# Layer 3 of a graph network: the chain from scores to probabilities turned by one group of slots

## The edit

In layer 3 (NC == 2) each step of the chain stands one group earlier. `score` is done for chunk c+2 behind group 2 of chunk c, `largest` for chunk c+1 ahead of group 0, `carries` behind group 0, `shift` behind group 1. TensorE's turns move with them, and its picks of own scores from groups 1 and 2 to groups 0 and 1. The turn of the scores has one more wait, on the probabilities of the chunk before. The score of chunk 1 and the one-hots of chunk 2 are made ahead of the loop. The branches for chunks of 32 slots, which no layer uses, go.

```diff
-    AT = (3, 4, 5, 6) if CS == 32 else (-1, 0, 1, 2)
+    AT = (2, -1, 0, 1) if NC == 2 else (-1, 0, 1, 2)
+    AHEAD_BY = (2, 1, 1, 1) if NC == 2 else (1, 1, 1, 1)
+    PICK_AT = (0, 1) if NC == 2 else (1, 2)
     LATE = (NC == 2, NC == 2, NC == 2, False)
...
             def turn_scores(c):
                 pe.wait_ge(S["scored"].sem, S["scored"].at(c + 1))
+                if AHEAD_BY[0] == 2 and c >= 1:
+                    pe.wait_ge(S["probs"].sem, S["probs"].at(c))
...
             for turn in turns[1:]:
                 turn(0)
+            if AHEAD_BY[0] == 2:
+                turn_scores(1)
...
-                    if c + 1 < NCH:
-                        for k, turn in enumerate(turns):
-                            if AT[k] == i - 1 and not LATE[k]:
-                                turn(c + 1)
+                    for k, turn in enumerate(turns):
+                        if c + AHEAD_BY[k] < NCH and AT[k] == i - 1 and not LATE[k]:
+                            turn(c + AHEAD_BY[k])
...
-                    elif c + 2 < NCH and i in (1, 2) and 8 * (i - 1) < chunks[c + 2][1]:
-                        pick_own(c + 2, 8, 8 * (i - 1))
+                    if c + 2 < NCH and i in PICK_AT and 8 * PICK_AT.index(i) < chunks[c + 2][1]:
+                        pick_own(c + 2, 8, 8 * PICK_AT.index(i))
...
             def chain(c, at):
-                if c < NCH:
-                    for k, step in enumerate(steps_of):
-                        if AT[k] == at:
-                            step(c)
-                            if CS == 16 and k == 0 and c + 1 < NCH:
-                                onehots(c + 1)
+                for k, step in enumerate(steps_of):
+                    ahead = c + AHEAD_BY[k]
+                    if AT[k] == at and ahead < NCH:
+                        step(ahead)
+                        if k == 0 and ahead + 1 < NCH:
+                            onehots(ahead + 1)
...
             for step in steps_of[1:]:
                 step(0)
+            if AHEAD_BY[0] == 2:
+                score(1)
+                onehots(2)
...
-                chain(c + 1, -1)
+                chain(c, -1)
...
-                    if HALVES and i == 1 and c + 2 < NCH:
+                    if HALVES and i == PICK_AT[0] and c + 2 < NCH:
                         own_half(c + 2, 0)
-                    chain(c + 1, i)
+                    chain(c, i)
```

More of the change, by code:

```diff
@@ L1811, in _ @@
             turn_scores(0)
-            if CS == 16 and NCH > 1:
-                pick_own(1, CS)
+            pick_own(1, CS)
             for turn in turns[1:]:
                 turn(0)
+            if AHEAD_BY[0] == 2:
+                turn_scores(1)
             for c, (s0, m) in enumerate(chunks):
@@ L1839, in _ @@
                         sums(gg, 3)
[L1840 to L1846, removed]
-                    elif c + 2 < NCH and i in (1, 2) and 8 * (i - 1) < chunks[c + 2][1]:
-                        pick_own(c + 2, 8, 8 * (i - 1))
+                    for k, turn in enumerate(turns):
+                        if c + AHEAD_BY[k] < NCH and AT[k] == i - 1 and LATE[k]:
+                            turn(c + AHEAD_BY[k])
+                    if c + 2 < NCH and i in PICK_AT and 8 * PICK_AT.index(i) < chunks[c + 2][1]:
+                        pick_own(c + 2, 8, 8 * PICK_AT.index(i))
         @block.scalar
@@ L2056, in chain @@
             def chain(c, at):
-                if c < NCH:
-                    for k, step in enumerate(steps_of):
-                        if AT[k] == at:
-                            step(c)
-                            if CS == 16 and k == 0 and c + 1 < NCH:
-                                onehots(c + 1)
-                            if CS == 32 and k == 3 and c + 1 < NCH:
-                                onehots(c + 1)
+                for k, step in enumerate(steps_of):
[4 more added lines that the diff above has]
+                            onehots(ahead + 1)
             onehots(0)
@@ L2070, in _ @@
             score(0)
[L2071 to L2074, removed]
+            onehots(1)
+            if HALVES:
+                own_half(1, 0)
             for step in steps_of[1:]:
                 step(0)
-            if NCH > 1 and CS == 32:
-                onehots(1)
+            if AHEAD_BY[0] == 2:
+                score(1)
+                onehots(2)
             for gg in range(2):
```

## The computation

```python
def _gat_conv(x, src, dst, W, a_src, a_dst, bias, heads, out_ch, n_nodes):
    h = (x @ W).reshape(n_nodes, heads, out_ch)
    alpha_s = jnp.einsum('nhc,hc->nh', h, a_src)
    alpha_d = jnp.einsum('nhc,hc->nh', h, a_dst)
    e = jax.nn.leaky_relu(alpha_s[src] + alpha_d[dst], negative_slope=0.2)
    m = jax.ops.segment_max(e, dst, num_segments=n_nodes)
    ex = jnp.exp(e - m[dst])
    denom = jax.ops.segment_sum(ex, dst, num_segments=n_nodes)
    a = ex / (denom[dst] + 1e-16)
    msg = h[src] * a[:, :, None]
    out = jax.ops.segment_sum(msg, dst, num_segments=n_nodes)
    return out.reshape(n_nodes, heads * out_ch) + bias
...
out1 = _gat_conv(x_norm, src, dst, W1, a_src1, a_dst1, b1, 4, 64, n)
out2 = _gat_conv(x_norm, src, dst, W2, a_src2, a_dst2, b2, 8, 32, n)
x_cat = jax.nn.elu(jnp.concatenate([out1, out2], axis=-1))
unified = x_cat @ Wu + bu
return residual + unified
```

## Where the time went without the edit

| | before |
|---|---|
| time, median of 3 runs | 4073.66 us (4069.93 to 4081.87) |
| the profiled execution, its own time | 4067.13 us |
| its span | 4065.3 us |
| VectorE busy | 3082.1 us (76%) |
| TensorE busy, matmul | 2792.6 us (69%) |
| GpSimd busy | 2533.7 us (62%) |
| ScalarE busy | 1744.0 us (43%) |
| mean granted TensorE clock | 0.759 |

### One profiled run, no edit

How to read it: one execution, slowest core, us unless ns; L and a number is a source line. 1 busy time by engine, 2 the same in 40 slices (tenths; PEclk the granted TensorE clock), 3 DMA queues, 4 the chain that set the end, 5 groups by cost and what they waited for, 6 DMA issues and landing times. The chain is left out here.

```text
span 4065.3 us, 63673 instructions
## 1 busy us (share of the span) xinstructions
PE 2792.6 (69%) x14313; PEld 1853.6 (46%) x14365; DVE 3082.1 (76%) x9554; ACT 1744.0 (43%) x6718; POOL 2533.7 (62%) x2337
## 2 busy tenths in 40 slices
PE   2677266756777773577777647777775588888776
PEld 1455134434444442344444434444443355555554
DVE  9998499976666666477777657877876688888886
ACT  0333011213343434467667523343433366666665
POOL 0577677027777770577777477777743577666722
PEclk9898688976666665666666766666766799898999
DMA  1221111124444440455555334444431677777732
GB/s 49 65 66 49 28 30 51 37 60 126 129 132 126 130 117 11 140 136 145 146 137 145 70 102 128 130 130 125 132 76 62 210 226 220 209 206 208 208 85 71
DMA packets 229353, 472.63 MB, mean 116 GB/s; under 512 B 67882, under 2 KB 119710, under 8 KB 228798
## 3 DMA queue, kind: packets, MB, share of 16 engines
q0 software_dynamic: 116096, 315.14, 29.3%
q1 hardware_dynamic: 112924, 153.66, 12.0%
HBM read 440.49 MB, written 28.11 MB: 115 GB/s over the span
## 5 line engine op out<-in xcount | busy, mean ns | idle before, releaser
L1664 POOL DMA_INDIRECT rows.1<-feats,by_dst_other.1 x464 | 498.3, 1074 | 316.8 <-POOLq L948 175.7
L1664 POOL DMA_INDIRECT rows.2<-feats,by_dst_other.1 x464 | 494.2, 1065 | 273.4 <-issue 134.1
L1664 POOL DMA_INDIRECT rows.4<-feats,by_dst_other.1 x464 | 523.8, 1129 | 220.9 <-issue 178.3
L1664 POOL DMA_INDIRECT rows.3<-feats,by_src_other.1 x440 | 469.9, 1068 | 145.6 <-issue 129.9
L405 POOL DMA_INDIRECT by_src_records<-k_rec.1,r_idx.1 x416 | 431.4, 1037 | 166.8 <-issue 122.6
L1874 ACT ACTIVATE rows.4<-rows.4,xres.1 128x65 f32<-128x65 f32 x1856 | 448.0, 336 | 0.9
L1874 ACT ACTIVATE rows.2<-rows.2,e_prob.2 128x33 f32<-128x33 f32 x1856 | 397.8, 312 | 0.0
L1776 PE MATMUL m_p.3<-rows.3,m_oh.3 128*128 128x260 f32 x880 | 379.7, 582 | 23.5 <-DVE rows.3 L2034 23.4
L1795 PE MATMUL m_p.4<-rows.4,xres.1 128*128 128x264 f32 x1044 | 316.0, 432 | 104.7 <-DVE rows.4 L2034 65.5
L1795 PE MATMUL m_p.2<-rows.2,m_oh.2 128*128 128x272 f32 x522 | 258.2, 595 | 30.4 <-issue 16.8
L1795 PEld LDWEIGHTS m_p.4<-rows.4,xres.1 128*128 128x128 f32 x1044 | 202.7, 208 | 166.5 <-DVE rows.4 L2034 76.7
(11 more groups left out here) (743 smaller groups left out, 6573.1 us busy)
## 6 DMA issues: line engine op xcount, KB each, us to landing
e_line.1<-by_dst_own_row SPq DMA_DIRECT2D x29, 512.0 KB, 4.0
e_line.2<-by_dst_own_row SPq DMA_DIRECT2D x29, 512.0 KB, 4.5
e_line.4<-by_dst_own_row SPq DMA_DIRECT2D x58, 256.0 KB, 5.5
e_line.3<-by_src_own_row SPq DMA_DIRECT2D x27, 512.0 KB, 3.9
r_lows.1<-by_src_low_rows SPq DMA_DIRECT2D x26, 512.0 KB
r_lows.2<-by_dst_low_rows SPq DMA_DIRECT2D x26, 512.0 KB
xres.1<-by_dst_masks SPq DMA_DIRECT2D x232, 48.0 KB
e_mask.2<-by_dst_masks SPq DMA_DIRECT2D x29, 320.0 KB
```

What stands on the lines that cost most here:

```text
L1664: pool.indirect_dma_start(out=rows[:, s % RING, :], out_offset=None, in_=feats, in_offset=bass.IndirectOffsetOnAxis(ap=g.other[:, s:s + 1] ...
```

## Measured

The kernel now needs 0.69% more time.

The kernel became slower: the median went from 4073.66 to 4102.88 us (4093.54 to 4106.45), ratio 1.0069, 95% interval [1.0049, 1.0089]. The profiled execution took 4093.54 us, with a span of 4091.7 us.

What follows compares the result with a forecast made beforehand. VectorE and TensorE were taken to limit layer 3's chunks in turns. A gain of 1.2 us over 29 chunks, 35 us, less 2 us for the longer start, from 4073.7 us gave 4040 us, range 4012 to 4074.

Steps and rivals of the forecast that it cites:

- TensorE's 2.3 us wait at the second group: Layer 3, once a chunk: TensorE stands about 2.3 us for scaled messages while VectorE does scores, one-hots and rescale.
- The price of 1.05 us: TensorE, ahead of the second group's wait: turn of the ends plus eight picks take 1.05 us, filling 1 to 1.5 us.
- filling TensorE's idle time gives VectorE its 1.2 us a chunk: Layer 3's 29 chunks: VectorE wins 1.2 us a chunk of at most 2.7 us it stands for slot sums.
- the half clock makes the wait cost twice: Second group, after TensorE's wait: four matmuls take 2.10 us where 1.06 is usual, the granted clock being half.
- the filled gap keeps the clock up: Second group: work ahead of TensorE's wait probably keeps the clock up for part of the slow matmuls, 1 us each four.
- The turn back of the exponentials in the third group: TensorE, third group: the turn back still waits, 0.6 us a chunk before, perhaps 1 us after; a give-back.
- The longer start: Start of layer 3: the longer start takes 2 us off the gain.
- The way to the other side that was named: Scores two chunks ahead need rows the 48-slot ring frees late; VectorE waiting 1 us a chunk gives 4103 us; slower 0.11.

## Afterwards

### Why the prediction was wrong

The forecast was 4040 us (4012 to 4074), with slower given 0.11. Measured were 4102.88 us, 0.7% slower.

- **The main cause, and the step that failed.** Behind the chain's second step, `largest`, TensorE has a short turn, the turn of the ends, and after the change eight picks of own scores stand behind it, ahead of the second group's sums. The prediction priced the turn and the picks at about 1.05 us and let them fill 1 to 1.5 us of TensorE's 2.3 us wait at the second group. The picks alone took 3.07 us from the end of that turn (3521.36 to 3524.43 in one chunk's timeline). TensorE has just waited for VectorE's maxima there and nothing is queued, so each four picks first idle some 0.65 to 0.69 us for a register load and the divisions on it. The second group's sums started 3.19 us after VectorE's rescale of the accumulator, which opens a chunk, instead of 1.99 (medians). VectorE's wait ahead of the second group's first add rose from 0.72 to 1.64 us a chunk. With the register loads alone moved ahead of the wait, the picks left where they were, those 3.07 us became 1.68, the sums started at 2.00 us and the kernel took 4072.67 us against 4073.34 before on the same chip (ratio 1.0001, interval [0.9984, 1.0019]). With the picks put ahead of the waiting turn it took 4079.08 us. With only the picks moved in the kernel before, and no turn of the chain, it took 4112.1 us. The price of 1.05 us was read from one chunk; in another of the kernel before, the same picks stand at 3567.08 and 3568.57 with 0.19 and 0.65 us of idle time ahead of them. Between 3300 and 3800 us such gaps came to 7.1 us in 20 places before and 27.3 us in 43 after. The Trainium skill, "Advanced Engine Details and Errata", section "Sequencer and Instruction Queues", says that engine instructions go into a queue and more can be read and queued while the sequencer runs a control instruction. The trace agrees in that the changed kernel's second eight picks of a chunk, behind queued matmuls, show no idle time in any of 26 chunks, and the first eight, behind a wait, show two gaps.
- **That filling TensorE's idle time gives VectorE its 1.2 us a chunk.** This failed too. Even with the cost above removed, a chunk takes 25.41 us against 25.51. VectorE's busy time is unchanged, and its waits only changed places: 2.80 us a chunk before and 2.89 with the loads moved (3.95 as changed). One of them, 0.79 us, now stands ahead of the rescale. It follows the maxima's last short step, where the scores' one-hots stood before; that it is VectorE's own register load coming out behind a wait in the same way is my reading, which no run isolates. The kernel before has a like wait where its short steps of the carries end:

```profile
3520.95 0.70 DVE L2052 TENSOR_TENSOR acc.4<-acc.4,m_p.4 128x528 f32 x1 [0.57 <-issue]
```

- **That the half clock makes the wait cost twice.** The prediction took one chunk, where the four matmuls behind TensorE's wait for scaled messages took 2.10 us, for all. In the kernel before they took 1.3 us or less in 16 of 26 chunks, and VectorE's wait ahead of the second group's first add was 0.71 to 0.75 us in all 26. So the half clock in that group cost VectorE nothing at that add. It isn't free over the chunk: the nine chunks with 1.88 us or more there were 25.73 to 26.12 us long, 25.84 on average, and the sixteen with 1.3 us or less 25.45, eleven of them 25.01 to 25.09. That is about 0.4 us a chunk that goes with the half clock; no run isolates it.
- **That the filled gap keeps the clock up.** It went the other way: after the change the same four matmuls took 1.95 us or more in 24 of 26 chunks, with a granted clock of 0.50 from 3525 to 3531 us; over 3300 to 3800 us the granted clock was 0.91 before and 0.89 after. This alone didn't make the kernel slower: with the register loads moved ahead of the wait the same matmuls took 1.53 us or more in every chunk, at a mean clock of 0.90, and the loss was gone. What a clock kept up in every group would give wasn't measured. Filler matmuls in the idle time, added where the picks stand ahead of the waiting turn, kept the second group at full clock in 21 of 26 chunks, but the half clock then came in the third group, and the kernel took 4083.81 us against 4079.08 without filler. The Trainium skill, "TensorE: Matmul & The Clock Gate", section "Part 1: The HAM clock gate", says that the clock follows how busy TensorE has been recently. The trace agrees for the group right behind the filler; for the kernel's time it brought nothing.
- **The turn back of the exponentials in the third group.** TensorE waits 27.0/18 = 1.5 us a chunk for the exponentials, more than the 1 us that was guessed, and it costs VectorE little: the add behind it waits 0.33 us a chunk, against 0.10 for the same add before. With the picks put back into the second and third groups the kernel took 4120.0 us, and VectorE's next add waited 1.24 us a chunk, where 0.84 were before; there the turn back, the picks and sums at half clock follow each other, and no run separates them.
- **The longer start.** It was put at 2 us and measured 5.9 us (36.5 against 30.6 us from the first one-hots to the first add). VectorE now makes the second chunk's scores and maxima before its first add. The wait for gathered rows inside it grew by 2.1 us, as VectorE's timeline shows, first in the kernel before, then after:

```profile
3229.27 0.36 DVE L1946 TENSOR_TENSOR xres.1<-xres.1,rows.4 128x192 f32<-128x192 f32 x1 [2.64 <-DMA rows.4<-feats,by_dst_other.1]
```

```profile
3222.07 0.36 DVE L1946 TENSOR_TENSOR xres.1<-xres.1,rows.4 128x192 f32<-128x192 f32 x1 [4.77 <-DMA rows.4<-feats,by_dst_other.1]
...
3245.85 0.36 DVE L1946 TENSOR_TENSOR xres.1<-xres.1,rows.4 128x192 f32<-128x192 f32 x1 [0.49 <-DMA rows.4<-feats,by_dst_other.1]
```

- **The way to the other side that was named,** that VectorE waits 1 us a chunk for gathered rows. Its 4103 us happen to be the measured time, but its mechanism isn't there: past the start VectorE waits for gathers once, the 0.49 us at 3245.85, and from 3300 to 3800 us it idles 0.6 us in all ahead of the scores' first step, over 18 chunks. The number agreed by chance.

### What to carry to other kernels

A group of instructions with register work in it has two prices: its busy time while enough matmuls are queued ahead, and its busy time plus the register work right behind a wait. One chunk of a timeline may show only one of them, so read several. When such a group is moved, look at whether it lands behind a semaphore wait, and if it does, issue the loads ahead of the wait. And idle time of one of two coupled engines is worth filling only if the other's chain gets shorter; here VectorE's didn't, even with the fault mended.

### What the runs showed of the hardware

- Eight short matmuls with one register load for each four took 3.07 us from the end of the matmuls ahead of them, right behind a wait, and 1.68 us at the same place with the two loads ahead of the wait, both at a granted clock of 1.00. So a load with its divisions works out at about 0.7 us there, half of the difference. Behind queued matmuls the profile shows eight such matmuls without idle time, in 0.37 us; why their records are so much shorter there isn't shown. The idle time is labelled "issue"; that it is register work was shown by moving the loads.
- Filling TensorE's idle time with 1.5 us of matmuls a chunk didn't remove its half-clock stretch but moved it from one group to the next: four matmuls took 1.16 us in the second group and 2.10 in the third.
- Half clock on TensorE need not show at the next wait. In 26 chunks of the kernel before, VectorE's wait for the second group's first sums was 0.71 to 0.75 us, with four matmuls at 1.16 us in some and 2.13 us in others; the chunks with 1.88 us or more were 0.4 us longer on average.
